# Expert groups of 256 slots: one expert for each half of a group, in place of one for the whole

## The chip, the cores and the metric

The kernel runs on one core of a Trainium2 chip. The metric is the device time of one execution in microseconds, as the median of several. A core has TensorE (matrix products; in the profile PE, its weight loads PEld), VectorE (DVE), ScalarE (ACT), GpSimd (POOL) and SyncE (SP). Each has an instruction stream of its own, and they meet at semaphores only. TensorE's clock is granted in two levels, 1.2 and 2.4 GHz; the profile gives it as a share, 0.5 or 1.00.

## What is computed

The input is 32 sequences of 256 tokens with 128 features (8192 tokens, 64 tiles of 128). A routed feed-forward, an attention and the same feed-forward again are added to it:

```python
def ffn(x):                                   # x is layernorm(x)
    logits = x @ gate_w.T + expert_bias       # 12 experts: 8 with weights, 4 that pass x through
    topk_logits, topk_idx = top_k(logits, 2)
    topk_w = softmax(topk_logits)
    h = silu(x @ w1[e].T)                     # 128 -> 256, for the chosen e < 8
    y = h @ w2[e].T                           # 256 -> 128
    return sum of w[e] * y[e] + w_zero * x    # e >= 8 gives x itself
x = x + 0.5 * ffn(layernorm(x))
x = x + attention(layernorm(x))               # 16 heads of 8, softmax with a banded prior
x = x + 0.5 * ffn(layernorm(x))
```

## The kernel before

The tokens go through each feed-forward in five segments, ten in all (`SEG`, of 8, 8, 16, 16, 16, 16, 16, 16, 8 and 8 tiles). The route of a segment is on VectorE: layer norm, the two best experts of each token, how many tokens each expert has (TensorE's `count_ranks` adds them up), and from that a place for each token and choice (`expert_bases`, `token_slots`). An expert's tokens stand in slots that follow one another, and each expert begins at a multiple of `GS` = 256 slots, so that a group of 256 slots belongs to one expert. The loops are unrolled and know nothing of the counts, so a segment always runs as many groups as the worst case may need (`groups`): 23 for 16 tiles, 15 for 8, 198 in all. VectorE writes into `owner` which expert each group has.

GpSimd scatters the tokens' rows (bf16 high and low parts) into `xg` in DRAM with one indirect DMA for each tile and choice. SyncE then reads a group transposed into `x_cols` (L306), up to nine groups ahead of the stores. For each group TensorE runs `up` (L394 to L406): for each of two halves `c` of the 256 hidden features three products of 256 columns (L403 w_hi by hi, L404 w_hi by lo, L405 w_lo by hi). ScalarE takes SiLU of the bank twice (L700 float, L702 bf16), VectorE takes their difference `h_lo` (`low_part`, L1120), and TensorE runs `down` (L408 to L422): for each `c` and each half `j` of the 256 tokens three products of 128 columns (L418, L420, L421). ScalarE copies the result to `y_rows` (L708), SyncE stores it to `yg` (L314), and GpSimd gathers from there for each token when the whole segment is stored.

The weights of all experts lie in one tile, `w_all`, 1024 columns for an expert. Which slice a matmul reads is known only at run time: `load_owners` (L388 to L392) reads up to eight entries of `owner` into TensorE's registers, and `e + c * P` and the like are the addresses of the four slices of an up and the four of a down. In the profile TensorE's sequencer then shows FUSED_REGOPS at the lines of the matmuls and TENSOR_LOAD at L390.

The order of each engine is written out by hand. In `experts(q, nxt)` iteration g of TensorE is up(g), an owner read after g = 7 and 15, down(g-2), and, if the next segment is routed beside it, `turn_tokens` in iterations 8 to 11, `gate_logits` in 9 to 12 and `count_ranks` in 17. VectorE has in iteration g: h_lo(g), then in 0 to 3 the token statistics, in 4 the moments, in 6 to 9 the norms, in 13 `first_choice`, in 14 `second_choice`, in 16 `weights`, in 17 `expert_bases`, in 18 `token_slots`, and in 19 to 22 the adds of the zero experts (L1088), one block of four tiles each; it runs to iteration 22 also where there are fewer groups. `up` waits for the transposed columns and for `hi_ready` of the group two before, `down` for `lo_ready` of its own group and `y_ready` of the one two before.

Expert phases and attention turns follow one another: segments 0 and 1 first, then 16-tile segments 2 to 6 after some turns of attention each, segment 7 (routing segment 8 beside it), and after the last turn the route of segment 9 and the groups of 8 and 9, with nothing of attention beside them. In this text "segment 3" stands for its expert phase.

## Time and profile before

| | |
|---|---|
| median of 3 runs | 1860.22 us (1858.22 to 1863.65) |
| the profiled execution | 1866.2 us |
| its span in the profile | 1864.3 us |
| TensorE busy, share of the span | 66% |
| VectorE | 58% |
| ScalarE | 41% |
| GpSimd | 33% |
| mean granted clock of TensorE | 0.811 |

The profile is that of one execution. A row of the timeline is the start, the duration, the engine and line, what is written and read, and in brackets how long the engine had been idle and what ended that. "issue" means that it waited for nothing that the profile shows. Matmuls overlap: their pace is the distance from start to start, not their duration. The sequencer's own instructions (PEldq for TensorE, SPq for SyncE) don't count as busy.

### The profile page before, as it was taken

The numbers are of one execution on the slowest core, as the hardware profiler recorded it, in microseconds if no ns is written. First come the engines' busy times: TensorE is split into PE (matmuls) and PEld (weight loads), VectorE is DVE, ScalarE is ACT, GpSimd is POOL, SyncE is SP. The second block draws the span as 40 slices with busy tenths as digits, with TensorE's granted clock in tenths as the row PEclk, the third lists the DMA queues.
The fourth block names the chain that finished last, engine by engine and source line by source line (L and its number), as shares of the span: only waits on it lengthen the run. The fifth ranks groups of instructions, "written<-read, shape, count | busy, mean of one in ns | idle before, by whom it ended". The sixth has DMA issues, their size and how long they took to land.

```text
span 1864.3 us, 34907 instructions
## 1 busy us (share of the span) xinstructions
PE 1235.8 (66%) x11014; PEld 791.4 (42%) x11014; DVE 1078.4 (58%) x4387; ACT 772.0 (41%) x1548; POOL 616.5 (33%) x698
## 2 busy tenths in 40 slices
PE   2475658756798756687666786668876657827453
PEld 2354326433456533365333563334653336404342
DVE  5456546645687754587555774557765545606423
ACT  0352336433456533366333653334653335404243
POOL 3742540344201244311344113332114440370433
PEclk9886678977899887789877897779988778858676
DMA  6356005110103110132100231001331005210153
GB/s 202 78 122 204 24 21 115 39 28 20 28 2 80 47 31 21 23 66 72 24 21 20 62 84 26 20 17 26 66 84 23 22 21 112 61 46 18 42 120 99
DMA packets 211858, 104.34 MB, mean 56 GB/s; under 512 B 119970, under 2 KB 201905, under 8 KB 211428
## 3 DMA queue, kind: packets, MB, share of 16 engines
q1 hardware_dynamic: 195300, 73.22, 16.3%
q0 software_dynamic: 16384, 28.89, 6.1%
q8 instruction: 97, 1.59, 0.4%
q14 instruction: 77, 0.63, 0.1%
HBM read 23.87 MB, written 56.92 MB: 43 GB/s over the span
## 4 chain that ended last, share of the span: by engine, by line
PE 30%; DVE 23%; another core or an unknown queue 20%; issue 16%; ACT 5%; POOL 3%; DMA 2%; SPq 0%; DVEq 0%; POOLq 0%; ACTq 0%
DVE dump L1217 7%; PE banks L534 4%; PE banks L551 4%; PE banks L536 3%; DVE h_lo L1120 2%; PE banks L362 2%; ACT q_sel L737 2%; PE banks L498 2%; PE banks L506 2%; PE banks L628 1%; PE banks L403 1%; DVE x_all L1088 1%; PE banks L418 1%; DVE x_all L1111 1%
## 5 line engine op out<-in xcount | busy, mean ns | idle before, releaser
L748 ACT ACTIVATE probs<-banks 128x512 f32<-128x512 f32 x512 | 283.3, 598 | 535.0 <-remote 263.9
L1217 DVE CUSTOM_DVE_ANT_0 dump<-banks,prior_f 128x256 bf16<-128x256 f32 x1024 | 378.1, 419 | 138.1 <-remote 106.1
L840 POOL DMA_INDIRECT big<-yg,slots x256 | 246.8, 964 | 380.5 <-DMA yg<-y_rows 277.5
L506 PE MATMUL banks<-q_op,k_op 32*128 32x256 bf16 x1024 | 156.2, 298 | 229.8 <-issue 142.9
L827 POOL DMA_INDIRECT xg<-xs,slots x256 | 258.9, 1011 | 112.7 <-issue 95.8
L1120 DVE TENSOR_TENSOR h_lo<-h_f,h_hi 128x512 bf16<-128x512 f32 x198 | 135.1, 688 | 181.3 <-ACT h_hi L702 135.9
L534 PE MATMUL banks<-prior_hi,ident_r 128*128 128x372 f32 x512 | 217.4, 425 | 0.0
L878 POOL TENSOR_SCALAR a_var_eps<-a_meanvar 128x2 f32<-128x2 f32 x32 | 6.1, 192 | 587.6 <-DVE a_meanvar L971 587.6
L551 PE MATMUL banks<-probs,v_op 128*32 128x256 f32 x2048 | 187.4, 432 | 17.5 <-issue 17.2
L418 PE MATMUL banks<-w_all,h_hi 128*128 x792 | 160.5, 231 | 56.7 <-DVE h_lo L1120 32.9
L498 PE MATMUL banks<-k_op,q_op 32*128 32x256 bf16 x1024 | 164.7, 300 | 38.9 <-DVE row_max L1217 33.4
L536 PE MATMUL banks<-prior_lo,ident_r 128*128 128x372 f32 x512 | 187.0, 365 | 0.0
L506 PEld LDWEIGHTS banks<-q_op,k_op 32*128 32x128 bf16 x1024 | 49.4, 93 | 300.7 <-issue 271.0
L700 ACT ACTIVATE h_f<-banks 128x512 f32<-128x512 f32 x198 | 118.5, 599 | 132.8 <-PE banks L405 102.9
L403 PE MATMUL banks<-x_cols,w_all 128*128 128x256 bf16 x396 | 119.1, 301 | 71.1 <-DMA x_cols<-xg 37.6
L420 PE MATMUL banks<-w_all,h_hi 128*128 x792 | 156.9, 232 | 1.6 <-issue 1.6
L421 PE MATMUL banks<-w_all,h_lo 128*128 x792 | 156.2, 231 | 1.7 <-issue 1.7
L1247 DVE SCALAR_TENSOR_TENSOR k_op<-banks,bias_col,k_sel 128x256 bf16<-128x256 f32 x128 | 56.0, 479 | 173.2 <-ACT k_sel L737 148.3
L534 PEld LDWEIGHTS banks<-prior_hi,ident_r 128*128 128x128 f32 x512 | 107.6, 210 | 64.3 <-issue 64.3
L405 PE MATMUL banks<-x_cols,w_all 128*128 128x256 bf16 x396 | 119.1, 301 | 4.1 <-issue 4.1
L404 PE MATMUL banks<-x_cols,w_all 128*128 128x256 bf16 x396 | 119.5, 302 | 1.4 <-issue 1.4
L702 ACT ACTIVATE h_hi<-banks 128x512 bf16<-128x512 f32 x198 | 117.9, 596 | 0.0
(173 smaller groups left out, 2441.8 us busy)
## 6 DMA issues: line engine op xcount, KB each, us to landing
yg<-y_rows SPq DMA_DIRECT2D x198, 128.0 KB
xg<-zeros SPq DMA_DIRECT2D x2, 2944.0 KB, 14.5
xg<-xs,slots POOLq DMA_INDIRECT x256
big<-yg,slots POOLq DMA_INDIRECT x256
xg<-zeros SPq DMA_DIRECT2D x2, 1920.0 KB, 11.4
x_cols<-xg SPq DMA_TRANSPOSE x198
out<-x_all SPq DMA_DIRECT2D x3, 1024.0 KB
big<-in_w SPq DMA_DIRECT2D x2, 1024.0 KB, 7.2
```

The source lines that it names most:

```text
L418: pe.matmul(o, h_hi[:, n % 4, cols], w_hi, start=c == 0 and j == 0, stop=False, skip_group_check=True)
L420: pe.matmul(o, h_hi[:, n % 4, cols], w_lo, start=False, stop=False, skip_group_check=True)
L498: return pe.matmul(banks[:, MX[v % 2], bass.ts(k, L)], q_op[r:r + 32, par, g, bass.ts(qt, P)], k_op[r:r + 32, par, g, :], start=True, stop ...
L506: return pe.matmul(banks[:, ST[u % 2], bass.ts(k, L)], k_op[r:r + 32, par, g, bass.ts(kt, P)], q_op[r:r + 32, par, g, :], start=k == 0, st ...
L534: pe.matmul(o[:, :, c0:c1], ident_r[:], bc(prior_hi[:, kt, c0:c1], 1, 2), start=False, stop=True, skip_group_check=True)
L536: mm = pe.matmul(o[:, :, c0:c1], ident_r[:], bc(prior_lo[:, kt, c0:c1], 1, 2), start=False, stop=True, skip_group_check=True)
L551: mm = pe.matmul(banks[32 * j:32 * j + 32, PV[gp], bass.ts(k, L)], v_op[:, par, kt, J * (2 * gp + k) + j, :], probs[:, w // 2 % 2, j, bass ...
L748: act.activation(probs[:, q % 2, u % 4, :], banks[:, ST[u % 2], :], ACT.Exp).then_inc(A["exp_done"], 1)
L827: pool.indirect_dma_start(xg[q], bass.IndirectOffsetOnAxis(slots[:, q % 4, c, t:t + 1], 0), xs[:, q % 2, t, :], None, bounds_check=groups[ ...
L840: pool.indirect_dma_start(y_back[:, i, c, :], None, yg[q], bass.IndirectOffsetOnAxis(slots[:, q % 4, c, t:t + 1], 0)).then_inc(gathered[i] ...
L1120: dve.tensor_tensor(h_lo[:, n % 4, :], h_f[:, n % 3, :], h_hi[:, n % 4, :], ALU.subtract).then_inc(C["lo_ready"], 1)
L1217: i = dve.tensor_tensor_reduce(dump[:, 2 * (v % 2) + k, :], banks[:, MX[v % 2], bass.ts(k, L)], prior_f[:, qt, :], 1.0, LOWEST, ALU.add, A ...
```

## The change

The places of an expert now begin at multiples of 128 slots (`HS`), and each half of a group has an owner of its own. A group stays 256 slots for the transposes, SiLU, h_lo, the copies and the stores. The worst case is then 20 groups for 16 tiles and 12 for 8, 168 in all. `owner`, `past` and `first_slot` have two entries a group; `load_owners` reads eight entries for four groups, after every fourth group; `up` runs, for each `c` and each half `j`, three products of 128 columns in place of three of 256; `down` takes its slices inside the loop over `j`.

```diff
@@ -60,7 +60,8 @@
     HALF = 5
     TS = max(n for _, n in SEG)
     GS = 256
-    groups = [(2 * n * P + FE * (GS - 1)) // GS for _, n in SEG]
+    HS = 128
+    groups = [-(-(2 * n * P + FE * (HS - 1) + 1 - HS) // GS) for _, n in SEG]
     NG = max(groups)
     SLOTS = NG * GS
     FAR = float(8 * SLOTS)
@@ -124,7 +125,7 @@
         ones_h = sb("ones_h", [P, P], BF16)
         zeros = sb("zeros", [P, 2 * D], BF16)
         rank = sb("rank", [P, E])
-        first_slot = sb("first_slot", [P, NG])
+        first_slot = sb("first_slot", [P, 2 * NG])
         neg_half = sb("neg_half", [P, TS])
 
 
@@ -165,9 +166,9 @@
         slot0 = sb("slot0", [P, TS])
         slot1 = sb("slot1", [P, TS])
         slots = sb("slots", [P, 4, 2, TS], I32)
-        past = sb("past", [1, NG, FE])
-        owner_f = sb("owner_f", [1, NG])
-        owner = sb("owner", [1, 4, (NG + 7) // 8 * 8], I32)
+        past = sb("past", [1, 2 * NG, FE])
+        owner_f = sb("owner_f", [1, 2 * NG])
+        owner = sb("owner", [1, 4, (2 * NG + 7) // 8 * 8], I32)
 
 
         x_cols = sb("x_cols", [P, RX, 2, GS], BF16)
@@ -386,23 +387,25 @@
                 count_ranks(q)
 
             def load_owners(q, g):
-                n = min(8, groups[q] - g)
-                return nc.values_load_multi_w_load_instructions(
-                    owner[0:1, q % 4, g:g + n], engines=[pe.engine], min_val=0, max_val=(FE - 1) * WE,
+                n = min(8, 2 * (groups[q] - g))
+                read = nc.values_load_multi_w_load_instructions(
+                    owner[0:1, q % 4, 2 * g:2 * g + n], engines=[pe.engine], min_val=0, max_val=(FE - 1) * WE,
                     skip_runtime_bounds_check_because="owner is min(FE - 1) times WE")[1]
+                return {g + i: read[2 * i:2 * i + 2] for i in range(n // 2)}
 
             def up(q, g, e):
                 n = G0[q] + g
                 pe.wait_ge(cols_in[n % RX], 16 * (n // RX + 1))
                 wait(pe, C["hi_ready"], n - 1)
-                hi, lo = x_cols[:, n % RX, 0, :], x_cols[:, n % RX, 1, :]
                 for c in range(2):
-                    o = banks[:, U[n % 2], bass.ts(c, GS)]
-                    w_hi = w_all[:, bass.ds(e + c * P, P)]
-                    w_lo = w_all[:, bass.ds(e + 256 + c * P, P)]
-                    pe.matmul(o, w_hi, hi, start=True, stop=False)
-                    pe.matmul(o, w_hi, lo, start=False, stop=False)
-                    mm = pe.matmul(o, w_lo, hi, start=False, stop=True)
+                    for j in range(2):
+                        hi, lo = x_cols[:, n % RX, 0, bass.ts(j, HS)], x_cols[:, n % RX, 1, bass.ts(j, HS)]
+                        o = banks[:, U[n % 2], bass.ds(c * GS + j * HS, HS)]
+                        w_hi = w_all[:, bass.ds(e[j] + c * P, P)]
+                        w_lo = w_all[:, bass.ds(e[j] + 256 + c * P, P)]
+                        pe.matmul(o, w_hi, hi, start=True, stop=False)
+                        pe.matmul(o, w_hi, lo, start=False, stop=False)
+                        mm = pe.matmul(o, w_lo, hi, start=False, stop=True)
                 mm.then_inc(C["up_done"], 1)
 
             def down(q, g, e):
@@ -410,9 +413,9 @@
                 wait(pe, C["lo_ready"], n + 1)
                 wait(pe, C["y_ready"], n - 1)
                 for c in range(2):
-                    w_hi = w_all[:, bass.ds(e + 512 + c * P, P)]
-                    w_lo = w_all[:, bass.ds(e + 768 + c * P, P)]
                     for j in range(2):
+                        w_hi = w_all[:, bass.ds(e[j] + 512 + c * P, P)]
+                        w_lo = w_all[:, bass.ds(e[j] + 768 + c * P, P)]
                         o = banks[:, Y[n % 2], bass.ts(j, P)]
                         cols = bass.ds(c * GS + j * P, P)
                         pe.matmul(o, h_hi[:, n % 4, cols], w_hi, start=c == 0 and j == 0, stop=False,
@@ -428,11 +431,11 @@
                 pe.wait_ge(R["owners_ready"], q + 1)
                 for g in range(max(ng + 2, 18 if nk else 0)):
                     if g == 0:
-                        held.update(zip(range(8), load_owners(q, 0)))
+                        held.update(load_owners(q, 0))
                     if g < ng:
                         up(q, g, held[g])
-                    if g % 8 == 7 and g + 1 < ng:
-                        held.update(zip(range(g + 1, g + 9), load_owners(q, g + 1)))
+                    if g % 4 == 3 and g + 1 < ng:
+                        held.update(load_owners(q, g + 1))
                     if 2 <= g < ng + 2:
                         down(q, g - 2, held.pop(g - 2))
                     if 8 <= g < 8 + nk:
@@ -797,7 +800,7 @@
             pool.memset(scan2[:], 0.0)
             pool.memset(base[:], FAR)
             pool.memset(ones_h[:], 1.0)
-            pool.iota(first_slot[:], pattern=[[GS, NG]], base=0, channel_multiplier=0,
+            pool.iota(first_slot[:], pattern=[[HS, 2 * NG]], base=0, channel_multiplier=0,
                       allow_small_or_imprecise_dtypes=True)
             pool.iota(rank[:], pattern=[[-1, E]], base=E, channel_multiplier=0,
                       allow_small_or_imprecise_dtypes=True).then_inc(pool_set, 1)
@@ -1056,19 +1059,19 @@
                 nt = SEG[q][1]
                 dve.wait_ge(R["ranked_done"], q + 1)
                 counts = banks[:, GR, RK + nt * E:RK + nt * E + FE]
-                link(dve.tensor_scalar(n_shift[:], counts, 1.0 / GS, (GS - 1.0) / GS - 0.5 + 0.5 / GS,
+                link(dve.tensor_scalar(n_shift[:], counts, 1.0 / HS, (HS - 1.0) / HS - 0.5 + 0.5 / HS,
                                        ALU.mult, ALU.add))
                 link(dve.tensor_scalar(n_round[:], n_shift[:], MAGIC, None, ALU.add))
-                link(dve.tensor_scalar(scan0[:, 4:], n_round[:], -MAGIC, float(GS), ALU.add, ALU.mult))
+                link(dve.tensor_scalar(scan0[:, 4:], n_round[:], -MAGIC, float(HS), ALU.add, ALU.mult))
                 link(dve.tensor_tensor(scan1[:, 4:], scan0[:, 4:], scan0[:, 3:3 + FE], ALU.add))
                 link(dve.tensor_tensor(scan2[:, 4:], scan1[:, 4:], scan1[:, 2:2 + FE], ALU.add))
                 link(dve.tensor_tensor(ends[:], scan2[:, 4:], scan2[:, 0:FE], ALU.add))
-                dve.tensor_tensor(past[:], bc(first_slot[0:1, :], 2, FE), bc(ends[0:1, :], 1, NG), ALU.is_ge)
+                dve.tensor_tensor(past[:], bc(first_slot[0:1, :], 2, FE), bc(ends[0:1, :], 1, 2 * NG), ALU.is_ge)
                 link(dve.tensor_tensor(base[:, 0:FE], ends[:], scan0[:, 4:], ALU.subtract))
 
             def token_slots(q):
                 link(dve.tensor_reduce(owner_f[:], past[:], AX.X, ALU.add))
-                dve.tensor_scalar(owner[:, q % 4, 0:NG], owner_f[:], FE - 1.0, float(WE), ALU.min,
+                dve.tensor_scalar(owner[:, q % 4, 0:2 * NG], owner_f[:], FE - 1.0, float(WE), ALU.min,
                                   ALU.mult).then_inc(R["owners_ready"], 1)
                 nt = SEG[q][1]
                 dve.tensor_tensor(slot_e[:, 0:nt], banks[:, GR, RK:RK + nt * E].rearrange("p (t e) -> p t e", e=E),
```

## Rows read from the trace of the kernel before

**Rows 1.** The page, chain that ended last: shares by engine.
```profile
PE 30%; DVE 23%; another core or an unknown queue 20%; issue 16%; ACT 5%; POOL 3%; DMA 2%; SPq 0%; DVEq 0%; POOLq 0%; ACTq 0%
```

**Rows 2.** Timeline of PE, segment 2: start us, duration us, line, tiles.
```profile
292.50 0.27 PE L405 MATMUL banks<-x_cols,w_all 128*128 128x256 bf16 x1
292.61 0.22 PE L418 MATMUL banks<-w_all,h_hi 128*128 x1
292.67 0.22 PE L420 MATMUL banks<-w_all,h_hi 128*128 x1
```

**Rows 3.** Instructions of L418: count, durations min/median/max in ns, first and last start.
```profile
L418 PEldq FUSED_REGOPS  x396: 46/46/712, 64.9 to 1832.8; - x198
```

**Rows 4.** Timeline of PEld, segment 2, first weight loads of a down.
```profile
295.56 0.10 PEld L418 LDWEIGHTS banks<-w_all,h_hi 128*128 128x128 bf16 x1 [0.41 <-issue]
295.68 0.10 PEld L420 LDWEIGHTS banks<-w_all,h_hi 128*128 128x128 bf16 x1
295.70 0.10 PEld L421 LDWEIGHTS banks<-w_all,h_lo 128*128 128x128 bf16 x1
```

**Rows 5.** Timeline of DVE, second half of segment 3 and start of attention.
```profile
601.17 0.69 DVE L1120 TENSOR_TENSOR h_lo<-h_f,h_hi 128x512 bf16<-128x512 f32 x1 [1.50 <-ACT h_hi L702]
...
609.41 0.69 DVE L1120 TENSOR_TENSOR h_lo<-h_f,h_hi 128x512 bf16<-128x512 f32 x1
...
611.87 0.69 DVE L1120 TENSOR_TENSOR h_lo<-h_f,h_hi 128x512 bf16<-128x512 f32 x1 [0.22 <-DVE base L1067]
...
614.76 0.68 DVE L1120 TENSOR_TENSOR h_lo<-h_f,h_hi 128x512 bf16<-128x512 f32 x1
615.37 1.13 DVE L1088 SCALAR_TENSOR_TENSOR x_all<-xn,w_zero,x_all 128x128 f32<-128x128 f32 x4
...
619.72 0.68 DVE L1120 TENSOR_TENSOR h_lo<-h_f,h_hi 128x512 bf16<-128x512 f32 x1
...
622.68 0.42 DVE L1217 CUSTOM_DVE_ANT_0 dump<-banks,prior_f 128x256 bf16<-128x256 f32 x1 [1.22 <-PE banks L498]
```

**Rows 6.** Timeline of PE, segment 3: first up, last down, first attention matmul.
```profile
570.32 0.28 PE L403 MATMUL banks<-x_cols,w_all 128*128 128x256 bf16 x1 [2.11 <-issue]
...
620.55 0.23 PE L418 MATMUL banks<-w_all,h_hi 128*128 x1 [0.74 <-DVE h_lo L1120]
...
622.07 0.26 PE L506 MATMUL banks<-q_op,k_op 32*128 32x256 bf16 x1 [0.52 <-ACT y_rows L708]
```

**Rows 7.** Instructions of L390, the owner read on TensorE's sequencer.
```profile
L390 PEldq TENSOR_LOAD <-owner x26: 587/653/1305, 60.6 to 1819.5; - x26
```

**Rows 8.** Timeline of PE, segment 3: the rank matmuls.
```profile
609.08 0.91 PE L375 MATMUL banks<-chosen,ones_h 128*128 128x192 bf16 x16
```

**Rows 9.** Timeline of PE, segment 7: first up, first attention matmul behind it.
```profile
1544.92 0.39 PE L403 MATMUL banks<-x_cols,w_all 128*128 128x256 bf16 x1 [12.23 <-DMA x_cols<-xg]
...
1591.35 0.26 PE L506 MATMUL banks<-q_op,k_op 32*128 32x256 bf16 x1 [0.52 <-ACT y_rows L708]
```

**Rows 10.** Timeline of PE, segment 8: end of the stretch beside the scatter.
```profile
1773.24 0.29 PE L418 MATMUL banks<-w_all,h_hi 128*128 x1 [3.10 <-ACT y_rows L708]
```

**Rows 11.** Timeline of ACT: last y of segment 8 and of segment 9.
```profile
1787.93 0.39 ACT L708 ACTIVATE y_rows<-banks 128x256 f32<-128x256 f32 x1 [0.94 <-PE banks L421]
...
1833.56 0.38 ACT L708 ACTIVATE y_rows<-banks 128x256 f32<-128x256 f32 x1 [0.87 <-PE banks L421]
```

**Rows 12.** Timeline of PE, segment 9: end of the stretch beside the gather.
```profile
1814.17 0.37 PE L403 MATMUL banks<-x_cols,w_all 128*128 128x256 bf16 x1 [1.04 <-issue]
```

**Rows 13.** Timeline of SP, segment 7: two stores, a transpose of 1.19 us between them.
```profile
1568.48 0.58 SPq L314 DMA_DIRECT2D yg<-y_rows  x1
...
1570.34 0.58 SPq L314 DMA_DIRECT2D yg<-y_rows  x1
```

**Rows 14.** Windows, segment 3: us, busy (count) by engine, PEclk, DMA share, GB/s.
```profile
582.00:598.00 16.00, 13.48 (x120) 12.40 (x119) 11.77 (x29) 8.08 (x17) 1.50 (x1) 0.79 0.45 91
598.00:610.00 12.00, 9.58 (x126) 8.35 (x124) 9.01 (x25) 8.29 (x19) 0.00 (x0) 1.00 0.55 134
```

## The prediction

> **What bounds the kernel now.** I read the chain of work first: its largest share by engine is TensorE at 30%, VectorE has 23%, and 16% is "issue", time in which an engine waits for nothing that the profile shows [rows 1]. No single engine binds, so the change has to be costed stage by stage. The diff only touches the expert phases, ten stretches of 15 or 23 groups. In each I looked at four clocks: TensorE's array, TensorE's instruction stream, VectorE's program order and SyncE's DMA queue.
>
> The array: in steady running a matmul of 256 columns takes 0.11 us from start to start and one of 128 columns 0.055 (292.61 to 292.67) [rows 2]. An up is 6 of the former, a down 12 of the latter, 0.67 us each, 1.33 for a group.
>
> The stream: the weight slices of a group sit at addresses that hang on the owner read into a register, so each slice costs one address calculation on TensorE's own sequencer. The line of the down's first matmul has 396 of them for 198 groups, 2 a group [rows 3]; with the lines of w_lo in the down and of both slices in the up it is 8 a group. What one costs is seen where the queue has run empty: the weight load of L418 starts at 295.56, that of L420, in front of which the next calculation stands, at 295.68, that of L421, which needs none, at 295.70 [rows 4]. So a calculation holds the stream for 0.12 to 0.13 us, I take 0.125, and a matmul next to nothing. A wait there costs at most 0.15: h_lo of the last group ends at 620.40 (619.72 plus 0.68) and the down starts at 620.55, with the wait and the first calculation in between [rows 5, 6]; I take 0.10. Now a half group (an up or a down) is 4 x 0.125 + 0.1 = 0.6 us of stream, under the array's 0.67: hidden. That cover is what the change spends.
>
> **The change part by part.**
> (a) Three groups less a segment, 198 to 168. Everything that goes by groups falls by 15%: transposes, stores, SiLUs, h_lo.
> (b) The calculations. Each half of a group has its own slices, so an up needs 8 calculations and so does a down: 8 x 0.125 + 0.1 = 1.1 us of stream for a half group, 2.2 a group, against 0.67 and 1.33 of array, whose column count does not change. The stream is now the slowest clock of a group. A segment needs 20 x 2.2 = 44 us of it, where it needed 23 x 1.33 = 31 of the array.
> (c) The owner reads. There are 26 now, of 0.65 us [rows 7]; every fourth group instead of every eighth gives 6 x 5 + 4 x 3 = 42.
> (d) VectorE: `past` and its reduction grow from 184 to 320 elements in one partition, which the rows don't show; by h_lo's 512 elements in 0.68 us [rows 5] 136 elements more are worth up to 0.18 each, so 0 to 0.4 us a segment. I take 0.3, on the path in the two opening routings and the last one: +0.9. Smaller clears: nothing waits for them, 0.
>
> Now the stretches, each against its own before.
>
> Segments 2 to 6 (each with the routing of the next one; segment 3 read). Up(0) starts at 570.32 [rows 6]. By the end of up(13) the stream has done 14 ups and 11 downs, 25 x 1.1 = 27.5, three reads 1.95 and twelve routing waits 1.2: 30.7. A SiLU pair later (1.2) comes h_lo(13), at 31.9, against 30.9 before (601.17) [rows 5]. From there VectorE runs without a gap to h_lo(17), 8.2 us, which would be 40.1; but up(17) is done at 33 x 1.1 + 2.6 + 1.2 = 40.1, plus 1.2 is 41.3 (before 39.1, 609.41). The bases wait for down(15), 1.1, and the rank matmuls, 0.9 [rows 8], so for 42.2; they take 1.85 (609.41 + 0.61 to 611.87), h_lo(18) is at 44.2; the slots (611.87 to 614.76) 2.9 and 0.1 more, h_lo(19) at 47.2. That is the last group. Behind it (0.6) VectorE still has all four blocks of zero-expert adds, 1.05 each from start to start, which before stood between the h_lo of groups 19 to 22: it is free at 47.2 + 0.6 + 4.2 = 52.0, or 622.3, against its first attention instruction at 622.68 [rows 5]. TensorE is free earlier: 47.9 + 0.15 + 1.1 + 0.4 = 49.6, or 619.9, against 622.07 [rows 6]. So three groups less move the end of the phase by only -0.4 on VectorE and -2.1 on TensorE. I take VectorE's, as its maxima stand in front of the second step of scores: 5 x -0.4 = -2. The bounds are -2.1 and +2 each.
>
> Segment 7 (routing of 8 tiles only). Before: 1544.92 to 1591.35, 46.4 us [rows 9]. After: 40 halves, 44.0, four reads 2.6, seven routing waits 0.7, SiLU, h_lo and the last y 1.2, together 48.5; h_lo(19) behind the slots may add 0.9. I take +2.5 (0 to +5).
>
> Segment 8. Up to 1773.24, where down(5) starts after 3.1 us of idle time, TensorE has run in pieces only, beside GpSimd's scatter of segment 9 [rows 10]. After that came 8 ups and 10 downs, to the last y at 1787.93 + 0.39 [rows 11], 15.1 us. Now 6 ups and 8 downs are left: 15.4, one read 0.65, tail 0.9, together 17.0: +1.8. Segment 9 stands in the same way, beside the gather, to 1814.17 [rows 12]; then 11 ups and 13 downs took 19.8, to 1833.94 [rows 11]. Now about 19 halves: 20.9, two reads 1.3, tail 0.9, 23.1: +3.3. Behind both nothing is beside them but the gathers, which wait for the last y.
>
> Segments 0 and 1: segment 0 ends later, by some 1.5 us (its last 17 halves at 1.1), and the groups of segment 1 come later too, but its groups 12 to 14 no longer stand among the choices on VectorE, whose order ends that phase. I take 0, with 4 us either way.
>
> Sum: 0.9 - 2 + 2.5 + 1.8 + 3.3 = +6.5 us.
>
> A rule that speaks against the row: the Trainium skill, "TensorE: Matmul & The Clock Gate", section "Back-to-back issue gap", has about 81 ns a matmul for a stream of weight loads and matmuls of 128 columns. By it the new up would be 0.97 us of array instead of 0.67, still under the 1.1 of stream, so the forecast would stand, but the gain in the first rival below would shrink. The trace disagrees: 0.055 [rows 2].
>
> **The rivals.**
> The other side: the calculations hide after all (the two halves share them, or they run ahead behind the array), and three groups less count in full. VectorE's side of segments 2 to 6: before, a group at the end was 0.6 + 1.05 us, of which the 1.05 stays, 3 x 0.6 = -1.8 each, -9. Segment 7: three pairs of transpose and store on SyncE, 1.86 each [rows 13], -5.6. Segments 0, 1, 8, 9: three groups of 1.33 in each of 8 and 9, -8, and half of that in 0 and 1, -4. Sum -26.6. It decides where a group has under some 11 calculations (11 x 0.125 + 0.2 is about the 1.65 of VectorE). The gap of 0.12 between L418 and L420 speaks against it [rows 4]. Chance 0.12.
> TensorE's earlier end counts: 5 x -2.1 instead of 5 x -0.4, so +6.5 - 8.5 = -2. For it: the first attention matmul comes as soon as the last y is taken. Against: VectorE's first maxima would come no earlier than 622.3. Chance 0.18.
> The clock falls: a stream that feeds the array in pieces leaves gaps, and at 1.2 GHz 12 matmuls of 128 columns take 1.3 us, 0.2 over the stream. On some 100 of the 336 halves, those that wait for nothing else: about +20 on top, +26. The granted clock was 0.79 in 582 to 598, where TensorE had waited for the norms, and 1.00 in 598 to 610, where groups came every 2.2 us [rows 14]; that speaks against. The Trainium skill, same page, section "Part 1: The HAM clock gate", has it that the throttled state is the default and activity releases it; by that the thinner feed could lose the clock, and the second window says that this pace has kept it. Chance 0.10.
>
> **How the numbers follow.** The profiled execution took 1866.2 us (span 1864.3), 6.0 above the median of 1860.22; I carry the difference over. Forecast: 1860.2 + 6.5 = 1866.7, chance 0.60. TensorE's end: 1858. Calculations hidden: 1833.6. Clock: 1886. A measurement can tell about 0.3%, 5.6 us, from no change, so the bounds are 1854.6 and 1865.8. Of the forecast's 0.60, 0.45 lies above (the unknown terms lean on both sides of +6.5), 0.15 within; of TensorE's end 0.13 within, 0.05 below; hidden 0.12 below; clock 0.10 above. Faster 0.17, same 0.28, slower 0.55. The forecast's own range is 1856 to 1876; for 8 in 10 it reaches to the clock's case and leaves the hidden one out: 1850 to 1886.
>
> **What would show it.** The four lines of address calculations should have 672 each (168 x 4), where L418 has 396 now. In the new segment 7 groups should come every 2.2 us with matmuls in threes 0.25 us apart and TensorE's idle time put down to "issue"; if they come at 1.9 or less, the hidden case holds. In segment 3, h_lo(13) should come about 1 us later than before and the zero adds should stand alone at the end, with TensorE's first score before VectorE is free. From the first up of segment 8 to the last y of segment 9 it should be some 5 us longer. Wrong would be the prediction if calculations were merged, if the clock fell to 1.2 GHz through a phase, or if the stalls of segments 8 and 9 grow with the number of TensorE's instructions.

## The result, and the profile after

The changed kernel takes 1883.92 us (median of 10 runs, 1879.23 to 1887.73), the kernel before 1862.94 (10 runs beside them, 1858.22 to 1874.09). The ratio is 1.0108, 95% interval 1.0089 to 1.0128: slower by 21 us, where I had forecast 6.5. The profiled execution took 1887.08 us, its span is 1885.3 us, 21.0 over that of before.

From the page of the changed kernel: engines, the chain by engine.

```profile
PE 1272.5 (67%) x11482; PEld 803.1 (43%) x11482; DVE 1063.2 (56%) x4357; ACT 740.9 (39%) x1458; POOL 609.9 (32%) x698
...
PE 37%; DVE 21%; another core or an unknown queue 19%; issue 15%; ACT 4%; POOL 2%; DMA 1%; DVEq 0%; SPq 0%; POOLq 0%; ACTq 0%
```

TensorE has gone from 30% of the chain to 37% [rows 1], though it has as many columns to multiply per group and fewer groups. The sequencer's instructions, by line as in [rows 3] and [rows 7]:

```profile
L421 PEldq FUSED_REGOPS  x672: 2/46/710, 65.8 to 1853.8; - x168
L391 PEldq TENSOR_LOAD <-owner x42: 587/594/913, 61.1 to 1840.7; - x42
```

672 calculations and 42 reads, as counted ahead. What they do to TensorE is seen in its timeline in segment 7, where only eight tiles are routed beside the groups:

```profile
1586.34 0.23 PE L406 MATMUL banks<-x_cols,w_all 128*128 128x128 bf16 x1
...
1587.70 0.23 PE L421 MATMUL banks<-w_all,h_hi 128*128 x1
1587.83 0.23 PE L423 MATMUL banks<-w_all,h_hi 128*128 x1
1587.89 0.22 PE L424 MATMUL banks<-w_all,h_lo 128*128 x1
1587.95 0.23 PE L421 MATMUL banks<-w_all,h_hi 128*128 x1
...
1588.55 0.23 PE L406 MATMUL banks<-x_cols,w_all 128*128 128x128 bf16 x1
...
1590.77 0.23 PE L421 MATMUL banks<-w_all,h_hi 128*128 x1 [0.98 <-issue]
...
1591.92 0.23 PE L406 MATMUL banks<-x_cols,w_all 128*128 128x128 bf16 x1
```

The matmuls come in threes, 0.25 us from one three to the next (1587.70, 1587.95): two address calculations of 0.125, where three matmuls of 128 columns would take 0.17. From up to up it is 2.21 us (1586.34 to 1588.55), 1.1 for a half group of plain stream, as priced. With an owner read between, it is 3.37 to the next up, 1.16 more than without: the array stands idle for 0.98 of it ("issue"), and this read took 0.85 by its own row. The other reads of this segment cost 0.7, 0.8 and, behind the routing's own matmuls, nothing (up to up 2.88, 3.02 and 2.20). Without a read, transposes or logits, the eleven other steps from the third up on took 2.21 to 2.39 us, 2.27 in the mean.

Where the 21.0 us lie, by the first up of each segment in the two timelines (from the first up of one to the first up of the next, so each with the attention turns that follow):

| stretch | before, first up | after, first up | grown by | forecast |
|---|---|---|---|---|
| opening | 61.6 | 62.0 | +0.4 | +0.9 |
| segments 0 and 1 | to 283.3 | to 287.6 | +3.9 | 0 |
| segments 2 to 6 | to 1544.9 | to 1553.7 | +4.5 | -2.0 |
| segment 7 | to 1744.0 | to 1756.5 | +3.8 | +2.5 |
| segment 8 | to 1796.6 | to 1810.9 | +1.7 | +1.8 |
| segment 9 and the end | span 1864.3 | span 1885.3 | +6.7 | +3.3 |

In segments 2 to 6 the growth does not lie in the groups themselves. Added up from the two timelines, first up to last y, the five phases took 257.2 us where they had taken 259.2, and the attention turns behind them 1008.8 where they had taken 1002.4. Each column is one execution: a second one of the changed kernel (below) took 5.1 us less for this stretch (1260.9 for 1266.1). It was still 4.2 us over the kernel before with reads in fours, of the same comparison (1256.7), again with shorter phases (256.8 for 260.8) and longer turns (1004.2 for 995.9).

Segment 3 after, TensorE and then VectorE, as in [rows 6] and [rows 5]:

```profile
579.35 0.23 PE L406 MATMUL banks<-x_cols,w_all 128*128 128x128 bf16 x1 [2.10 <-issue]
...
628.75 0.23 PE L421 MATMUL banks<-w_all,h_hi 128*128 x1 [0.81 <-DVE h_lo L1123]
...
630.46 0.27 PE L509 MATMUL banks<-q_op,k_op 32*128 32x256 bf16 x1 [0.52 <-ACT y_rows L711]
```
```profile
612.72 0.69 DVE L1123 TENSOR_TENSOR h_lo<-h_f,h_hi 128x512 bf16<-128x512 f32 x1 [1.51 <-ACT h_hi L705]
...
624.24 0.48 DVE L1069 TENSOR_TENSOR past<-first_slot,ends 1x320 f32<-1x320 f32 x1
...
627.93 0.68 DVE L1123 TENSOR_TENSOR h_lo<-h_f,h_hi 128x512 bf16<-128x512 f32 x1
628.53 4.28 DVE L1091 SCALAR_TENSOR_TENSOR x_all<-xn,w_zero,x_all 128x128 f32<-128x128 f32 x16
632.73 0.41 DVE L1220 CUSTOM_DVE_ANT_0 dump<-banks,prior_f 128x256 bf16<-128x256 f32 x1
```

Counted from the first up (579.35), h_lo(13) comes at 33.4 (forecast 31.9), h_lo(19) at 48.6 (47.2), TensorE's first attention matmul at 51.1 (49.6; before 51.7) and VectorE's first maximum at 53.4 (52.0; before 52.4). Everything is 1.4 to 1.5 us late from h_lo(13) on, so the error is in the stream of the first fourteen groups. The order is as forecast: the four blocks of zero-expert adds stand alone at the end and TensorE is there before VectorE.

The clock, in the two windows of [rows 14] (their columns) and in segment 7:

```profile
582.00:598.00 16.00, 14.38 (x156) 11.16 (x154) 11.82 (x49) 9.73 (x20) 3.10 (x2) 0.95 0.55 106
598.00:610.00 12.00, 11.99 (x152) 11.02 (x150) 8.46 (x21) 8.65 (x18) 0.00 (x0) 1.00 0.36 90
1556.00:1602.00 46.00, 43.27 (x480) 33.19 (x477) 26.62 (x84) 28.99 (x60) 1.88 (x2) 0.99 0.41 99
```

0.95 and 1.00, and 0.99 through segment 7: the thinner feed held the full clock. The phase starts 9 us later than before, so the same times hold other groups; in the windows at the same distance from the first up, 591 to 607 and 607 to 619, it is 1.00 both times. The Trainium skill, "TensorE: Matmul & The Clock Gate", section "Part 1: The HAM clock gate", has it that the throttled state is the default and activity releases it: this feed was activity enough to keep it released, and the throttled level that I had feared did not come in these phases. In what is left of segment 9 behind its standstill the clock is near that of before too (0.86 in 1829 to 1855, 0.88 in 1814 to 1834 before).

### The profile page after: what moved, and what is told of

The parts are those of the page before. It is cut to its first block, busy times and chain, and to the rows that moved or that the text cites. A ratio compares the mean times of both kernels' runs of the same rounds, so it can differ in the third digit from the quotient of the medians.

```text
span 1885.3 us, 36633 instructions
## 1 busy us (share of the span) xinstructions
PE 1272.5 (67%) x11482; PEld 803.1 (43%) x11482; DVE 1063.2 (56%) x4357; ACT 740.9 (39%) x1458; POOL 609.9 (32%) x698
## 4 chain that ended last, share of the span: by engine, by line
PE 37%; DVE 21%; another core or an unknown queue 19%; issue 15%; ACT 4%; POOL 2%; DMA 1%; DVEq 0%; SPq 0%; POOLq 0%; ACTq 0%
DVE dump L1220 8%; PE banks L406 4%; PE banks L537 4%; PE banks L554 4%; PE banks L423 3%; PE banks L421 3%; PE banks L539 3%; PE banks L408 2%; PE banks L407 2%; PE banks L424 2%; PE banks L501 2%; PE banks L363 2%; ACT q_sel L740 2%; DVE x_all L1114 2%
## 5 line engine op out<-in xcount | busy, mean ns | idle before, releaser
L1123 DVE TENSOR_TENSOR h_lo<-h_f,h_hi 128x512 bf16<-128x512 f32 x168 | 115.8, 690 | 238.5 <-ACT h_hi L705 189.9
L406 PE MATMUL banks<-x_cols,w_all 128*128 128x128 bf16 x672 | 154.8, 239 | 76.8 <-DMA x_cols<-xg 36.9
L554 PE MATMUL banks<-probs,v_op 128*32 128x256 f32 x2048 | 188.3, 433 | 17.9 <-issue 17.6
L501 PE MATMUL banks<-k_op,q_op 32*128 32x256 bf16 x1024 | 164.2, 298 | 43.9 <-DVE row_max L1220 38.3
L703 ACT ACTIVATE h_f<-banks 128x512 f32<-128x512 f32 x168 | 100.4, 598 | 197.0 <-PE banks L408 156.3
L421 PE MATMUL banks<-w_all,h_hi 128*128 x672 | 152.0, 232 | 32.6 <-issue 20.4
L423 PE MATMUL banks<-w_all,h_hi 128*128 x672 | 152.5, 232 | 9.8 <-issue 9.4
L408 PE MATMUL banks<-x_cols,w_all 128*128 128x128 bf16 x672 | 155.2, 239 | 2.9 <-issue 2.9
L407 PE MATMUL banks<-x_cols,w_all 128*128 128x128 bf16 x672 | 151.8, 234 | 2.0 <-issue 2.0
L424 PE MATMUL banks<-w_all,h_lo 128*128 x672 | 148.2, 226 | 4.8 <-issue 4.8
L406 PEld LDWEIGHTS banks<-x_cols,w_all 128*128 x672 | 71.0, 106 | 104.6 <-issue 85.5
```

Of the source, the lines that this page charges most:

```text
L406: pe.matmul(o, w_hi, hi, start=True, stop=False)
L421: pe.matmul(o, h_hi[:, n % 4, cols], w_hi, start=c == 0 and j == 0, stop=False, skip_group_check=True)
L423: pe.matmul(o, h_hi[:, n % 4, cols], w_lo, start=False, stop=False, skip_group_check=True)
L501: return pe.matmul(banks[:, MX[v % 2], bass.ts(k, L)], q_op[r:r + 32, par, g, bass.ts(qt, P)], k_op[r:r + 32, par, g, :], start=True, stop ...
L554: mm = pe.matmul(banks[32 * j:32 * j + 32, PV[gp], bass.ts(k, L)], v_op[:, par, kt, J * (2 * gp + k) + j, :], probs[:, w // 2 % 2, j, bass ...
```

## The experiments

The address calculations are the suspect; the rivals are the other things that the change brings: more reads, ups in 128 columns, the order of VectorE's work. All ratios are to the kernel before as it ran beside them: 1849.35 us for the first four (on one chip), 1848.15 for the next four and 1865.28 for the last three (both on another). Its own time differs by 0.9% between the last two comparisons, so versions of different comparisons are set side by side by their ratios alone.

**Both halves with one expert: 8 calculations a group, 20 and 12 groups.**

```diff
                 for c in range(2):
+                    w_hi = w_all[:, bass.ds(e[0] + c * P, P)]
+                    w_lo = w_all[:, bass.ds(e[0] + 256 + c * P, P)]
                     for j in range(2):
 ...
-                        w_hi = w_all[:, bass.ds(e[j] + c * P, P)]
-                        w_lo = w_all[:, bass.ds(e[j] + 256 + c * P, P)]
```

(the same in the down). 

> The changed kernel, but the second half of a group takes the weight slices of the first half's expert, worked out once for both: 8 address calculations a group instead of 16. Groups (20 and 12), owner reads (42), matmuls of 128 columns and VectorE's work stay as changed; the second half's own expert is left out. Theory (the address calculations are the cost): the half group goes from 1.1-1.2 us back to 0.67, the whole gain of three groups less appears, minus some reads: about 22 us under the kernel before, near 1841 (1832 to 1848). Rival (the cost is in the reads, in the up cut to 128 columns, or in the shorter group count itself): it stays near the changed kernel, 1875 to 1885.

Measured: 1810.74 us, ratio 0.9792 (0.9741 to 0.9843). TensorE's sequencer has half of the calculations at each line:

```profile
L406 PEldq FUSED_REGOPS  x336: 42/44/46, 61.2 to 1769.1; - x168
```

and in segment 7 the matmuls of an up follow at the pace of the array, 0.055 us, through both halves:

```profile
1525.09 0.22 PE L406 MATMUL banks<-x_cols,w_all 128*128 128x128 bf16 x1
1525.15 0.22 PE L407 MATMUL banks<-x_cols,w_all 128*128 128x128 bf16 x1
1525.20 0.22 PE L408 MATMUL banks<-x_cols,w_all 128*128 128x128 bf16 x1
1525.26 0.22 PE L406 MATMUL banks<-x_cols,w_all 128*128 128x128 bf16 x1
```

The calculations are the cause: without eight of them the same kernel is 39 us faster than the kernel before instead of slower. That is more than the 22 I gave it. In segments 2 to 6 the groups, first up to last y, took 226.1 us (257.2 in the changed kernel), and the stretch with the turns behind them 1222.7 (1266.1).

**16 calculations a group with the groups of before.**

```diff
-    groups = [-(-(2 * n * P + FE * (HS - 1) + 1 - HS) // GS) for _, n in SEG]
+    groups = [(2 * n * P + FE * (GS - 1)) // GS for _, n in SEG]
 ...
-            pool.iota(first_slot[:], pattern=[[HS, 2 * NG]], ...
+            pool.iota(first_slot[:], pattern=[[GS, NG], [0, 2]], ...
```

(and GS for HS in the rounding of `expert_bases`). 

> The changed kernel's instructions (16 address calculations a group, two owners a group, reads every fourth group, up in 128 columns) with the groups as before: 23 and 15 of 256 slots, both halves with the same expert. It prices the instructions without the gain. Theory (a group costs 2.2 us or more of instruction stream whatever its number): three groups more than the changed kernel in each of ten segments, 6.6 us each, so about 60 us over the changed kernel where nothing hides them and at least half of that where it does: 1915 to 1950, best guess 1940. Rival (only reads and VectorE's longer pass count): 26 reads of 0.65 us and ten passes of 0.3, 20 us over the kernel before: 1883.

Measured: 1943.11 us, ratio 1.0491 (1.0433 to 1.0548): 94 us of cost, 3 over the best guess. The calculations of a line are 792:

```profile
L421 PEldq FUSED_REGOPS  x792: 2/46/701, 65.7 to 1913.3; - x198
```

**The up in 128 columns, nothing else.**

```diff
-                    o = banks[:, U[n % 2], bass.ts(c, GS)]
-                    pe.matmul(o, w_hi, hi, start=True, stop=False)
+                    for j in range(2):
+                        hi, lo = x_cols[:, n % RX, 0, bass.ts(j, P)], x_cols[:, n % RX, 1, bass.ts(j, P)]
+                        o = banks[:, U[n % 2], bass.ds(c * GS + j * P, P)]
+                        pe.matmul(o, w_hi, hi, start=True, stop=False)
 ...
```

> The kernel before with one edit: the up's matmuls are cut into 128 columns, 12 in place of 6, with the same 8 address calculations a group. Theory (a matmul of 128 columns costs half of one of 256, 0.055 us): within 4 us of the kernel before, 1863. Rival (a matmul of 128 columns in a stream with weight loads costs 0.081 us): an up grows by up to 0.3 us, 198 ups by up to 60 us, of which the stages bound by TensorE (7 to 9 and the reach of 0 and 1) show at least 15: 1878 or more.

Measured: 1857.01 us, ratio 1.0041 (1.0019 to 1.0063), 7.7 us, outside the 4 that I allowed and far under the rival's 15. The steady pace shows little of it: a plain group comes after 1.34 us instead of 1.32 to 1.33. The beginning of segment 9, beside GpSimd's gather, shows more:

```profile
1791.41 0.26 PE L421 MATMUL banks<-w_all,h_hi 128*128 x1 [0.50 <-issue]
1792.81 0.27 PE L422 MATMUL banks<-w_all,h_lo 128*128 x1 [1.14 <-issue]
1802.59 0.29 PE L404 MATMUL banks<-x_cols,w_all 128*128 128x128 bf16 x1 [9.51 <-ACT h_hi L703]
```

The matmul at 1792.81 is the 48th of the segment, and then TensorE stands still for 9.5 us. The changed kernel, its 48th matmul and the next:

```profile
1818.28 0.22 PE L424 MATMUL banks<-w_all,h_lo 128*128 x1
1829.98 0.29 PE L406 MATMUL banks<-x_cols,w_all 128*128 128x128 bf16 x1 [11.48 <-ACT h_hi L705]
```

The kernel before, the same place:

```profile
1804.88 0.22 PE L420 MATMUL banks<-w_all,h_hi 128*128 x1 [1.17 <-issue]
1805.60 0.23 PE L421 MATMUL banks<-w_all,h_lo 128*128 x1 [0.50 <-issue]
1810.44 0.39 PE L403 MATMUL banks<-x_cols,w_all 128*128 128x256 bf16 x1 [4.62 <-issue]
```

The 48th ends there too, at 1805.83, and from then to 1814.17 only three more get through [rows 12]. What ends the long standstill is named in the rows, and it is ScalarE. In the changed kernel it takes the SiLU of group 0, stands idle for 14.75 us with no releaser on this core, and up(3) starts 0.24 us after its h_hi of group 1:

```profile
1828.65 0.60 ACT L703 ACTIVATE h_f<-banks 128x512 f32<-128x512 f32 x1 [14.75 <-remote]
1829.15 0.59 ACT L705 ACTIVATE h_hi<-banks 128x512 bf16<-128x512 f32 x1
```

In the kernel before it gets through groups 0 and 1 first, and up(4) starts 0.24 us after its h_hi of group 2:

```profile
1809.12 0.60 ACT L700 ACTIVATE h_f<-banks 128x512 f32<-128x512 f32 x1 [8.38 <-remote]
1809.61 0.59 ACT L702 ACTIVATE h_hi<-banks 128x512 bf16<-128x512 f32 x1
```

So the 48 is the program's order and not a limit of TensorE: an up waits for `hi_ready` of the group two before, and 48 matmuls are four ups of 6 and two downs, or three ups of 12 and one down. All thirteen kept traces have this standstill behind the 48th, and it ends 0.2 to 0.3 us after an h_hi of ScalarE. In the four whose ups are of 6 matmuls here ScalarE took two groups before it stood still, in the nine with ups of 12 only one. Its next input was there: up(1) was done at 1813.59 and ScalarE idle from 1813.90. Why it stands still, and why sooner with the finer ups, the rows don't show; TensorE's own gaps of 0.5 to 1.2 us just ahead of the 48th are put down to "issue".

From the first up to the last y segment 9 took 37.3 us before (1796.62 to 1833.94) and 40.8 here. The remaining 4 us I can't place: one profiled execution doesn't settle them, for segment 3 took 54.9 us here, 51.7 before and 49.5 with reads in fours (below).

**VectorE's zero-expert adds earlier.**

```diff
-                    if 19 <= g < 19 + nk:
-                        add_zero_experts(nxt, g - 19)
+                    if 16 <= g < 16 + nk:
+                        add_zero_experts(nxt, g - 16)
```

> The changed kernel with one edit: VectorE's four blocks of zero-expert adds stand behind iterations 16 to 19 of a segment's groups instead of all behind group 19, so one is left behind the last h_lo instead of four. Theory (the end of VectorE's program sets when attention starts): some 3 us less in each of segments 1 to 6, 12 to 18 us under the changed kernel, 1866 to 1872. Rival (TensorE's last down sets it, and the adds are hidden beside the first scores): within 4 us of the changed kernel, 1880 to 1888.

Measured: 1893.91 us, ratio 1.0226 (1.0170 to 1.0281). That is 0.8% over the changed kernel's 1.0149 of the next comparison, whose interval it overlaps a little, and clear of the 1.0108 of the first. Both expectations missed. Segment 3:

```profile
628.77 1.14 DVE L1091 SCALAR_TENSOR_TENSOR x_all<-xn,w_zero,x_all 128x128 f32<-128x128 f32 x4
629.82 0.68 DVE L1123 TENSOR_TENSOR h_lo<-h_f,h_hi 128x512 bf16<-128x512 f32 x1
...
633.47 0.42 DVE L1220 CUSTOM_DVE_ANT_0 dump<-banks,prior_f 128x256 bf16<-128x256 f32 x1 [1.92 <-PE banks L501]
```
```profile
630.65 0.28 PE L421 MATMUL banks<-w_all,h_hi 128*128 x1 [2.80 <-DVE h_lo L1123]
...
632.64 0.37 PE L509 MATMUL banks<-q_op,k_op 32*128 32x256 bf16 x1 [0.52 <-ACT y_rows L711]
```

The first up stands at 579.3 as in the changed kernel. Three blocks of adds now stand ahead of h_lo(19), which comes at 629.82 instead of 627.93; TensorE waits for it and starts its scores 2.2 us later, and now VectorE waits for TensorE (1.92). Over segments 2 to 6 the groups take 267.9 us, first up to last y, 10.7 more than in the changed kernel. The order of the changed kernel was the better one.

**The changed kernel again**, in the comparison of the next three. 

> The changed kernel as it is, so that it stands beside the other experiments on the chip that they ran on. Both theories: the ratio of its own comparison again, 1.009 to 1.013.

Measured: 1875.77 us, ratio 1.0149 (1.0102 to 1.0197). It overlaps the interval of the first comparison.

**The kernel before with reads in fours.**

```diff
-                n = min(8, groups[q] - g)
+                n = min(4, groups[q] - g)
 ...
-                    if g % 8 == 7 and g + 1 < ng:
+                    if g % 4 == 3 and g + 1 < ng:
```

> The kernel before with one edit: owners are read in fours, every fourth group, 52 reads in place of 26 (everything else, 8 address calculations a group among it, as before). Theory (a read costs its own 0.65 us and only where TensorE's stream sets the pace, 11 of the 26 more): 2 to 7 us over the kernel before, best guess 4, ratio 1.002. Rival (a read also drains the queue of matmuls, and its price is above its duration): 26 x 0.65 or more, 15 us or more, ratio 1.008 or more.

Measured: 1849.24 us, ratio 1.0003 (0.9975 to 1.0030). Under the 2 to 7 us of the theory, and far from the rival. Where the stream has room a read costs nothing to be seen; where the stream is the bound it is the 0.7 to 1.2 us read above.

**The changed kernel in segments 0 to 6, the kernel before in 7 to 9.**

```diff
+    WHOLE = (7, 8, 9)
+    groups = [(2 * n * P + FE * (GS - 1)) // GS if q in WHOLE else -(-(2 * n * P + FE * (HS - 1) + 1 - HS) // GS)
+              for q, (_, n) in enumerate(SEG)]
 ...
+                if q in WHOLE:
+                    hi, lo = x_cols[:, n % RX, 0, :], x_cols[:, n % RX, 1, :]
```

> The changed kernel in segments 0 to 6, the kernel before in segments 7 to 9 (23 and 15 whole groups, 8 address calculations a group, reads every eighth group). Theory (in 7 to 9 no routing of 16 tiles stands beside the groups, so all of the stream's extra time shows there): the 3.9, 1.5 and 6.5 us that these three phases grew by come back, 12 us under the changed kernel (8 to 14), about 1.004 to 1.006 of the kernel before. Rival (the growth of 8 and 9 comes from GpSimd's scatter and gather meeting the groups elsewhere): less than 5 us under the changed kernel.

Measured: 1861.86 us, ratio 1.0072 (1.0046 to 1.0097), 13.9 us under the changed kernel of the same comparison, where 12 were expected. About half of the cost is in the last three phases. The rest, 0.7% over the kernel before, is in segments 0 to 6.

**The changed kernel with the routing two groups earlier.**

```diff
-                    if 8 <= g < 8 + nk:
-                        turn_tokens(nxt, g - 8)
-                    if 9 <= g < 9 + nk:
-                        gate_logits(nxt, g - 9)
-                    if nk and g == 17:
+                    if 6 <= g < 6 + nk:
+                        turn_tokens(nxt, g - 6)
+                    if 7 <= g < 7 + nk:
+                        gate_logits(nxt, g - 7)
+                    if nk and g == 15:
```

(and two earlier in the loops of VectorE and ScalarE). 

> The changed kernel with the routing of the next segment two groups earlier in the programs of TensorE, VectorE and ScalarE (norms from iteration 4, transposes and logits from 6, choices 11 and 12, ranks and bases 15, slots 16, zero-expert adds 17 to 20). VectorE's own order is relieved without its work getting in the way of h_lo(18) and h_lo(19). Theory (TensorE's stream sets h_lo(19) at 48.5 us after up(0) and with it the last down; VectorE's trailing adds are hidden under the first scores): the phases of segments 2 to 6 end as in the changed kernel, 0 to 6 us less in all. Rival (VectorE's order sets the end): 3 us less in each of segments 1 to 6, 15 us or more.

Measured: 1873.33 us, ratio 1.0143 (1.0096 to 1.0191), 2.4 us under the changed kernel. Segment 3, VectorE and TensorE; its first up is at 572.16:

```profile
620.60 0.69 DVE L1123 TENSOR_TENSOR h_lo<-h_f,h_hi 128x512 bf16<-128x512 f32 x1
621.21 2.18 DVE L1091 SCALAR_TENSOR_TENSOR x_all<-xn,w_zero,x_all 128x128 f32<-128x128 f32 x8
624.15 0.42 DVE L1220 CUSTOM_DVE_ANT_0 dump<-banks,prior_f 128x256 bf16<-128x256 f32 x1 [0.75 <-PE banks L501]
```
```profile
623.54 0.26 PE L509 MATMUL banks<-q_op,k_op 32*128 32x256 bf16 x1 [0.52 <-ACT y_rows L711]
```

TensorE starts attention 51.4 us after the first up, as in the changed kernel (51.1), though VectorE is now idle for 0.75 us and its first maximum has moved from 53.4 to 52.0. TensorE's stream sets the end of this phase, and taking VectorE's lateness away buys at most little: the two intervals overlap, and the rival's 15 us did not come. In the two profiled executions the stretch of segments 2 to 6 is 2.2 us shorter (1258.7 for 1260.9).

**12 calculations a group, 20 and 12 groups.** The edit of the first experiment in the up alone. 

> The changed kernel with the up alone taking the first half's expert for both halves: 4 address calculations in an up, 8 in a down, 12 a group (the second half's own expert in the up is left out). The kernel with 8 a group was 65 us under the one with 16. Theory (a group takes the slower of the stream, 0.125 us a calculation, and VectorE's 1.65 us or the array's 1.33): at 12 a group the stream is 1.5 to 1.9 us and still binds, so the first four calculations taken away bring most, 0.5 us in nearly all of 168 groups: 40 to 55 us under the changed kernel, 1.4% to 2.2% less, near or a little under the kernel before (ratio 0.985 to 0.995). Rival (each calculation costs the same, hidden by nothing): half of the 65 us, ratio 0.997 to 1.000.

Measured: 1844.09 us, ratio 0.9868 (0.9833 to 0.9903), 2.8% under the changed kernel's 1.0149. Segment 7 took 43.8 us, as with 8 calculations (43.9), where the changed kernel took 50.2: there the stream no longer ends the phase at 12, though its plain groups still come every 1.7 to 1.9 us instead of 1.34. In segment 9 it still costs: 38.6, against 33.6 with 8 and 43.9 with 16. That the changed kernel's ratio is of another comparison adds some tenths of a per cent of doubt.

**12 calculations a group, 23 and 15 groups.** The same edit on the second experiment. 

> 23 and 15 groups as in the kernel before, two owners a group and reads every fourth group, with 12 address calculations a group (up 4, down 8; both halves of a group have the same expert). At 8 calculations with the same reads it was 1.0003 of the kernel before, at 16 it was 1.049. Theory (hidden up to some 11 a group): 12 is just over the line, the first four cost little and the next four the rest: ratio 1.005 to 1.015. Rival (each calculation costs the same): half of the 94 us, ratio 1.022 to 1.027.

Measured: 1890.59 us, ratio 1.0130 (1.0103 to 1.0156). The two series side by side, ratio to the kernel before:

| calculations a group | 23 and 15 groups | 20 and 12 groups |
|---|---|---|
| 8 | 1.0003 | 0.9792 |
| 12 | 1.0130 | 0.9868 |
| 16 | 1.0491 | 1.0149 |

The upper row of the first column is the kernel before with reads in fours, whose ups are of 256 columns, while all the others have ups of 128; that alone was worth 0.4% (above), so its fair place is near 1.0044, an estimate from the two runs. The first four calculations then cost 0.9% and 0.8%, the next four 3.6% and 2.8%. The two lower rows of the first column differ in nothing but four calculations a group and compute the same. It is no straight line: up to about 12 they lie largely beside other work, and above that they are the bound. The last four cost 0.036 x 1850 = 67 us over 198 groups, 0.34 us a group, and 52 us over 168, 0.31; the stream's own 4 x 0.125 = 0.5 is the most that they could. At 16 calculations three groups less save 3.4%, at 12 2.6%, at 8 2.1% by the table and 2.5% by the estimate.

**The kernel before with the routing two groups earlier.** The edit of the changed kernel's own, above. 

> The kernel before with the routing of the next segment two groups earlier on TensorE, VectorE and ScalarE, its zero-expert adds beside groups 17 to 20. Theory (VectorE is the bound of the last ten of 23 groups, whatever the order in which it works): its work is spread over earlier groups, where it has idle time, so the phases of segments 2 to 6 end 1 to 2 us earlier each, ratio 0.995 to 1.000. Rival (norms and transposes come at iterations in which the row loads and the statistics are not through, and TensorE waits): 1.002 or more.

Measured: 1870.08 us, ratio 1.0018 (0.9993 to 1.0042). No gain; the interval holds "no change" and leaves out a gain of more than 0.1%. No version with an expert of its own for each half came out faster than the kernel before. A way to give each half its weights with 12 calculations might, at 0.987 by the kernel with the shared up, but I found none.

## Why the prediction was right, and where its sizes were off

Right in direction and mechanism: slower, because the address calculations of a group go from under the array's time to over everything else's. The range of 1850 to 1886 held 1883.92, near its end; the forecast's own, 1856 to 1876, did not. That the wide range held it was in part luck: it reached so far only for the case of the falling clock, and the clock did not fall. The growth was three times the forecast, from terms put too low or at nothing, as follows.

- The stream: 0.125 a calculation and 2.2 a group were right (2.21 read), the latter a little low in the mean (2.27 in segment 7).
- Calculations hidden (0.12): fell. The change of sign sits between 12 and 16 calculations, where I had put it at 11. Its price was off too: 26.6 for three groups less, where the kernel with 8 calculations gained 39. In its segment 3 the phase is 6.9 us shorter than before (44.8 against 51.7); I had let VectorE keep the 1.05 us of adds of each group and counted 1.8. Why so much more came off I didn't trace.
- TensorE's earlier end counts (0.18): its condition was half right, for the experiment with earlier routing shows that TensorE's end counts. With 8 calculations five phases that were 33.0 us shorter came with a stretch that was 38.9 shorter. Its size was wrong, since TensorE was not 2.1 us earlier but 0.6 (51.1 against 51.7), and it can't be all, since the stretch grew all the same.
- The clock (0.10): fell, 0.95 to 1.00 where it was to drop. Its premise of groups "every 2.2 us" in 598 to 610 holds only as a mean of 2.1: the single steps there went from 1.3 to 4.1.
- Segments 2 to 6, forecast -2, measured +4.5. VectorE's first maximum, which I let count, came 1.0 us later than before instead of 0.4 earlier; five times that is 5. But with that lateness taken away (routing two groups earlier) the stretch fell by only 2.2 us, so how much of the growth is VectorE's is open. The mis-sized term is the 30.7 us of stream up to up(13). I had added twelve waits of 0.1 for the routing. But its transposes and logits are matmuls that the stream used to hide and that now stand in line: in segment 3 an up follows the one before after 3.15 us where both stand between (599.62 to 602.77), against 2.2 without:

```profile
599.62 0.22 PE L406 MATMUL banks<-x_cols,w_all 128*128 128x128 bf16 x1
...
601.50 0.63 PE L354 MATMUL banks<-ident_f,xn 128*128 128x128 f32 x4
601.96 0.96 PE L363 MATMUL banks<-gate_t,xt_f 128*128 128x12 f32 x8
602.77 0.22 PE L406 MATMUL banks<-x_cols,w_all 128*128 128x128 bf16 x1
```

 The four steps from up(8) to up(12) took 2.7 us more than four plain groups, one read among them, where I had 1.85 (twelve waits and a read). The other two reads took 0.8 each, not 0.65. That is 1.1 of the 1.4 us by which h_lo(13) was late; the four plain steps between up(2) and up(7), 2.28 in the mean instead of 2.2, are another 0.3.
- Segments 0 and 1, forecast 0 (4 either way), measured +3.9. I had let VectorE's order end segment 1, and it does, but it ends later: the four blocks of adds of segment 1's routing run from 163.44 instead of 159.38.

```profile
163.44 4.28 DVE L1091 SCALAR_TENSOR_TENSOR x_all<-xn,w_zero,x_all 128x128 f32<-128x128 f32 x16
```

 The choices in front of them wait for TensorE's last logits, and start at 152.18 instead of 148.54:

```profile
152.18 0.36 DVE L1023 TENSOR_TENSOR logits<-banks,ebias_b 128x192 f32<-128x192 f32 x1 [1.63 <-PE banks L363]
```

 These logits stand behind groups in which TensorE's matmuls come with gaps of 0.5 to 1.8 us of "issue" (129 to 141 us): one step from up to up took 15.8 there, where before three slow steps took 3.7, 6.7 and 9.0. So it was not the steady 2.2 us that made them late. In the other pair of executions, the changed kernel again and the kernel before with reads in fours, this stretch grew by 7.6. That VectorE's order ends a phase does not make the phase safe from TensorE when its inputs come from there.
- Segment 7: 46.4 + 2.5 = 48.9 forecast, 50.2 measured (1553.68 to 1603.89). The four reads took the 2.6 that I had given them; the two steps with transposes and logits took 1.4 more than plain groups (0.4 and 1.0), where seven waits had been put at 0.7. The other 0.6 is no more than the plain steps give: eleven of 2.27 in the mean instead of 2.2 are 0.8.

```profile
1553.68 0.28 PE L406 MATMUL banks<-x_cols,w_all 128*128 128x128 bf16 x1 [12.22 <-DMA x_cols<-xg]
```
```profile
1603.50 0.39 ACT L711 ACTIVATE y_rows<-banks 128x256 f32<-128x256 f32 x1 [0.74 <-PE banks L424]
```

- Segment 8: +1.8 forecast, +1.7 measured. TensorE's pieces end at 1785.40, and from there to the last y it was 16.9 us where I had put 17.0. (Before, 7 ups and not 8 were left at 1773.24; the 15.1 us that I used were read, so nothing hangs on it.)
- Segment 9: forecast +3.3 for the groups behind the stall, measured +6.5. The stall ended 19.1 us after the first up (1810.85 to 1829.98) instead of 17.6 [rows 12], and 20 halves were left instead of 19; they took 24.8 us where 23.1 were put. The longer standstill is ScalarE's (above). I had named it among what would make the prediction wrong, "if the stalls of segments 8 and 9 grow with the number of TensorE's instructions", and had counted nothing for it. The last row of this phase, against [rows 11]:

```profile
1854.35 0.39 ACT L711 ACTIVATE y_rows<-banks 128x256 f32<-128x256 f32 x1 [0.75 <-PE banks L424]
```

- The opening: `past` takes 0.48 instead of 0.34 and its reduction 0.47 instead of 0.33, so 0.3 a segment as put.

## What to carry to other kernels

Weights that are picked at run time cost a register calculation in the engine's own instruction stream for each address, and a kernel can hide only as many as fit under its slowest other clock: count them for one unit of work before finer units are made of it. Here 15% fewer groups, each with twice the calculations, lost: the first four more a group cost little, 0.8% to 0.9%, and the next four more than the fewer groups gave. When an engine's stream becomes the bound, everything else in that stream (a register read, the routing's small matmuls) must be priced anew, at its full length and with the refill behind it.

## What the runs showed of the hardware

- An address calculation of TensorE takes 0.046 us by its own row, but 0.125 from start to start in the stream; a matmul that needs none follows after 0.055 to 0.06.
- An owner read (0.59 us in the median, 0.85 in the longest of segment 7) delays the next up by 0.7 to 1.2 us when the stream is the bound and no other matmuls cover it, and 26 more of them cost nothing that can be measured (0.9975 to 1.0030) when it is not.
- Beside GpSimd's gather of segment 9 ScalarE stands idle for 14.75 us in the changed kernel and 8.38 in the kernel before, though the next up has been done, and TensorE stands still behind it, in all thirteen kept traces behind its 48th matmul, because the up that follows waits for ScalarE. What ScalarE waits for the rows don't name.
